# Order of GpSimd's work: the context halves ahead of the root of x's variance, the last batch's coefficient ahead of its rows, and one row moved to VectorE

### What does this kernel compute?

```python
# x: (16, 512, 1024), ctx: (16, 512, 1024), mask: (16, 512)
scores = einsum('bsd,bmd->bsm', layernorm(x), ctx) / sqrt(1024)     # masked with -1e30
x1 = x + tanh(g_xattn) * (softmax(scores) @ ctx)
y0 = layernorm(x1)                                                  # over the 1024 features
xn = layernorm(y0) * gamma + beta
# each token picks one of 64 tiles of 16 features by the signs of xn (cluster, then tile)
u = clip((xn[slice] - tile_min) / (tile_max - tile_min + 1e-8), 0, 1 - 1e-6)   # min, max over all tokens
delta = (bases[tile, j, int(16 u)] + slopes[tile, j, int(16 u)] * frac) * output_scale[tile]
out = x1 + tanh(g_ffn) * (y0 + delta placed in the token's slice)
```

### What was edited?

On GpSimd, `split_context` moves ahead of `x_rstd` in every step. In the step in which the last batch is at lag 1, `coefficient` moves ahead of `first_rows`. In the step in which the last batch is at lag 2, GpSimd norms row 0 only, and VectorE norms row 1 (R - 3) ahead of row 3.

```diff
@@ first_rows(st), GpSimd
-                    for i in range(R - 2):
+                    for i in range(R - 3 if last_at(st, 2) else R - 2):
                         nc.gpsimd.tensor_scalar(normed_rows(st, 2)[:, i, :], X[:, st.row_slot(2), i, :],
                                                 RR[:, 1, i:i + 1], NMR[:, i:i + 1], ALU.mult,
                                                 ALU.add).then_inc(normed, 1)
@@ step(st), GpSimd
                 x1_statistics(st)
+                if last_at(st, 1):
+                    coefficient(st)
                 first_rows(st)
-                coefficient(st)
+                if not last_at(st, 1):
+                    coefficient(st)
                 centre_context(st)
...
                 if not (last_at(st, 1) or last_at(st, 2)):
                     first_output(st)
+                split_context(st)
                 x_rstd(st)
-                split_context(st)
                 chain.end(st)
@@ last_row(st), VectorE
+                    if last_at(st, 2):
+                        nc.vector.tensor_scalar(normed_rows(st, 2)[:, R - 3, :], X[:, st.row_slot(2), R - 3, :],
+                                                RR[:, 1, R - 3:R - 2], NMR[:, R - 3:R - 2], ALU.mult,
+                                                ALU.add).then_inc(normed, 1)
                     nc.vector.tensor_scalar(normed_rows(st, 2)[:, i, :], X[:, st.row_slot(2), i, :], RR[:, 1, i:i + 1],
                                             NMR[:, i:i + 1], ALU.mult, ALU.add).then_inc(normed_last, 1)
```

### What does the profiler show before the change?

How to read it: one execution, slowest core, us unless ns; L and a number is a source line. 1 busy time by engine, 2 the same in 40 slices (tenths; PEclk the granted TensorE clock), 3 DMA queues, 4 the chain that set the end, 5 groups by cost and what they waited for, 6 DMA issues and landing times.

```text
span 588.5 us, 10858 instructions
## 1 busy us (share of the span) xinstructions
PE 459.7 (78%) x3576; PEld 368.3 (63%) x3576; DVE 488.4 (83%) x1087; ACT 372.4 (63%) x687; POOL 401.2 (68%) x525
## 2 busy tenths in 40 slices
PE   1999898989898898989898989898865774676400
PEld 1988687868686877878787868686853542222100
DVE  3339689898988989898989898988997588999990
ACT  1468396968687787768696968687664668223200
POOL 2124859787787878787879787787846530667784
PEclk9999799999999999999999999999995866768755
DMA  7741261725343453616181625333000000000083
GB/s 289 265 179 37 97 227 55 269 106 217 145 179 144 180 193 131 259 63 251 78 318 58 266 108 216 145 144 143 2 2 0 1 2 0 5 4 6 6 310 126
DMA packets 19386, 76.87 MB, mean 131 GB/s; under 512 B 6064, under 2 KB 7040, under 8 KB 17280
## 3 DMA queue, kind: packets, MB, share of 16 engines
q1 hardware_dynamic: 17376, 75.73, 33.8%
q0 software_dynamic: 1664, 0.43, 0.4%
q10 hardware_dynamic: 288, 0.00, 0.0%
HBM read 42.17 MB, written 33.98 MB: 129 GB/s over the span
## 4 chain that ended last, share of the span: by engine, by line
POOL 32%; DVE 27%; PE 21%; issue 15%; ACT 3%; DMA 1%; POOLq 1%; DVEq 0%; ACTq 0%
DVE ST L1384 7%; POOL CTXL L574 6%; POOL RR L592 5%; DVE X L1334 5%; POOL out_dram L702 4%; PE PS L987 4%; PE PS L1038 4%; POOL VAR L587 3%; DVE XH L1553 3%; POOL CTXH L572 3%; PE PS L1040 3%; PE PS L1039 3%; POOL WV L589 3%; PE PS L974 3%; DVE CAND L1417 2%
## 5 line engine op out<-in xcount | busy, mean ns | idle before, releaser
L974 PE MATMUL PS<-CT,XT 128*128 128x128 f32 x1024 | 136.5, 279 | 2.1 <-ACT XT L739 2.0
L739 ACT ACTIVATE SG<-PS,GB 128x512 f16<-128x512 f32 x128 | 98.6, 776 | 53.8 <-PE PS L987 52.7
L974 PEld LDWEIGHTS PS<-CT,XT 128*128 128x128 f32 x1024 | 123.9, 191 | 8.6 <-ACT XT L739 4.8
L1334 DVE SCALAR_TENSOR_TENSOR X<-PS,COEF,X 128x512 f32<-128x512 f32 x128 | 92.1, 738 | 37.8 <-PE PS L1040 34.2
L987 PE MATMUL PS<-IDENT,XH 128*128 128x128 f32 x512 | 80.4, 282 | 22.4 <-issue 17.3
L1365 DVE COPY_PREDICATED XH<-KBITS,XH 128x1024 f32<-128x1024 int32 (+2 forms) x192 | 88.9, 534 | 3.3 <-DVE XH L1365 0.2
L987 PEld LDWEIGHTS PS<-IDENT,XH 128*128 128x128 f32 x512 | 62.4, 144 | 42.1 <-issue 28.7
L803 ACT ACTIVATE JUNK<-X 128x1024 bf16<-128x1024 f32 x64 | 67.3, 1051 | 30.1 <-DVE X L1334 30.1
L1384 DVE BATCH_NORM_STATS2 ST<-X 128x6 f32<-128x512 f32 x128 | 81.7, 682 | 4.0 <-DMA X<-in_x_dram 4.0
L702 POOL DMA_INDIRECT out_dram<-XH,IDX x52 | 61.5, 1182 | 32.8 <-DVE XH L1563 18.2
L739 ACT ACTIVATE XT<-PS 128x512 f32<-128x512 f32 x128 | 74.2, 600 | 15.1 <-PE PS L953 13.4
(11 more groups left out here) (166 smaller groups left out, 910.0 us busy)
## 6 DMA issues: line engine op xcount, KB each, us to landing
X<-in_x_dram SPq DMA_DIRECT2D x16, 2048.0 KB, 8.1
out_dram<-X SPq DMA_DIRECT2D x64, 512.0 KB, 2.9
CTX<-in_ctx_dram SPq DMA_DIRECT2D x16, 512.0 KB, 5.6
out_dram<-XH,IDX POOLq DMA_INDIRECT x52, 2.1
SLOPE<-L_ffn_spline_slopes_dram SPq DMA_DIRECT2D x1, 64.0 KB, 4.7
XN<-_L_ffn_spline_bases_dram SPq DMA_DIRECT2D x1, 64.0 KB, 2.2
XN<-L_ffn_spline_slopes_dram SPq DMA_DIRECT2D x1, 64.0 KB, 2.2
G<-in_g_xattn_dram ACTq DMA_DIRECT2D x1, 0.5 KB, 2.8
```

Source lines behind the costliest of these rows:

```text
L739: nc.scalar.activation(out, source, function, **more).then_inc(bank_free, 1)
L974: mm = nc.tensor.matmul(keys[:, i, :], XT[:, c % 4, i * P:(i + 1) * P], CT[:, c, :], start=False, stop=(c == NC - 1 and i == R - 1))
L1334: nc.vector.scalar_tensor_tensor(X[:, k, i, cols], OB[n % 2], COEF[:, i:i + 1], X[:, k, i, cols], ALU.mult, ALU.add, accum_out=OSUM[:, i, ...
```

### How fast was the old version?

| | before |
|---|---|
| time, median of 3 runs | 592.5 us |
| profiled execution: own time / span of the trace | 590.35 us / 588.5 us |
| mean granted TensorE clock, share of full | 0.91 |
| PE / PE weight loads busy | 459.7 us (78%) / 368.3 us (63%) |
| DVE (VectorE) busy | 488.4 us (83%) |
| ACT (ScalarE) busy | 372.4 us (63%) |
| POOL (GpSimd) busy | 401.2 us (68%) |
| chain that ended last, by engine | POOL 32%, DVE 27%, PE 21%, issue 15%, ACT 3% |

### What was predicted before the run?

The prediction took a loop through GpSimd to set the steady step, with TensorE's 1.53 us idle time capping the gain: 592.5 - 19.5 (15 steps of 1.3 us) - 3 (ending) = 570 us, range 562 to 582.

### What happened to the run time?

New time over old: 0.946, so faster.

| | before | after |
|---|---|---|
| time, median of 4 runs | 592.06 us (589.5 to 594.13) | 560.4 us (557.68 to 561.42) |
| profiled execution: own time / span | 590.35 / 588.5 us | 561.42 / 559.1 us |
| mean granted TensorE clock | 0.91 | 0.92 |
| PE / DVE / ACT / POOL busy, us | 459.7 / 488.4 / 372.4 / 401.2 | 447.2 / 461.4 / 370.5 / 396.9 |

The time is 0.946 of before, with a 95% interval of 0.9408 to 0.9512: 31.7 us less, where 22.5 us had been forecast.

A forecast was written before the change was run, and what follows sets the result against it.

The forecast's parts named there:

- the whole 3.64 us is not gained: Steady steps: moving the halves off GpSimd's loop gains less than their 3.64 us, since the next waits stand close behind.
- the wait that was named: Steady steps: the mean of squares also needs ScalarE's last square, ending near 414.0 us, so statistics gain about 1.5 us.
- 1.3 us a step: Steady steps: expected gain per step, with TensorE able to give back at most its 1.53 us idle before the normed rows.
- VectorE's bias would shrink and bring the gather forward: VectorE in each step: bias of 1.91 us beside the low half shrinks; gather and low probabilities come earlier by about as much.
- The forecast's way to a slower kernel: Low half stretches VectorE's readout additions, root late: about 1.5 us a step lost, 592 or 596 us; slower by over 1%: 0.04.
- 15 equal steps of 1.3 us: All 15 steps in which statistics follow a split gain 1.3 us each, 19.5 us together.
- the sum: The forecast's addition over the whole kernel: 592.5 - 19.5 - 3 = 570 us.
- 3 us in the ending: Last steps: the coefficient's move and the row's move to VectorE together save 3 us.
- 2.0 to 2.5 us at the last batch's readouts: Last steps: the coefficient no longer stands behind two rows of 2.88 us together, saving 2.0 to 2.5 us.
- the gain would pass on: Ending: a chain into the spline tail and the scatters follows, so the 3 us saved should reach the end.
- The row on VectorE, put at 1 us: Last steps: moving one row of 1.44 us off GpSimd saves perhaps 1 us more ahead of TensorE's last turn.

### Why was the prediction wrong in size and right in its cause?

**The main cause.** The context halves used to stand on GpSimd between the root of x's variance and the statistics, 3.64 us in every step, while GpSimd had idled 2.67 us just before. Moving them into that idle time, with nothing else changed, took the kernel from 590.67 to 560.71 us. All else together gives 1.3 us when made alone (589.39 us). With the halves moved but GpSimd held up by two idle powers behind the root, where the halves had stood (581.17 us), the steady step is 27.4 us again, where it was 27.5 us before and 25.8 us after: the steps shorten because GpSimd comes to its statistics earlier.

**That the whole 3.64 us is not gained: right in the steady steps.** They fell from 27.5 to 25.8 us. In the changed kernel the mean of squares waits 0.89 us for ScalarE's last square, the wait that was named.

**1.3 us a step, since TensorE has only 1.53 us of idle time to give back: the term that was too small.** The step gave back 1.7 us. One wait of one engine was taken as the bound. Over two steps TensorE was busy for 49.88 of 55 us before (225 to 280 us of the trace), and for 49.33 of 51.7 us after (224 to 275.7 us). Per step that is 2.6 and 1.2 us of idle time, so 1.4 us came out of it, 1.15 us of them at the wait that was read and the rest at others; the other 0.3 us is in its busy time, whose ends are modelled. The two paths that lead to the rows agree with 1.7 us. Counted from the start of the last readout addition, GpSimd's factors were ready at 11.28 us before and at 9.46 us after, and VectorE's low probabilities at 11.23 and 9.40 us. From the timelines, before and then after:

```profile
411.42 0.75 DVE L1334 SCALAR_TENSOR_TENSOR X<-PS,COEF,X 128x512 f32<-128x512 f32 x1 [1.41 <-PE PS L1040]
421.96 0.69 DVE L1316 TENSOR_TENSOR PTL<-PR,PTH 128x512 fp32r<-128x512 f32 x1
422.13 0.57 POOL L597 TENSOR_SCALAR NMR<-MR 128x4 f32<-128x4 f32 x1 [0.19 <-POOL YA L596]
```
```profile
254.72 0.75 DVE L1341 SCALAR_TENSOR_TENSOR X<-PS,COEF,X 128x512 f32<-128x512 f32 x1 [1.41 <-PE PS L1043]
263.47 0.65 DVE L1323 TENSOR_TENSOR PTL<-PR,PTH 128x512 fp32r<-128x512 f32 x1
263.71 0.47 POOL L597 TENSOR_SCALAR NMR<-MR 128x4 f32<-128x4 f32 x1 [0.19 <-POOL YA L596]
```

**That VectorE's bias would shrink and bring the gather forward: right; what it was worth is not settled.** The bias fell from 1.91 to 0.16 us, and the low probabilities came earlier by 1.8 us. Without GpSimd's part that gives nothing in the steady steps: with GpSimd alone put back to its old time, by the two idle powers, the step is 27.4 us and VectorE waits 1.71 us for the factors (581.17 us for the kernel). Whether GpSimd's part gives the whole gain without VectorE's is not shown. With two more maxima ahead of the bias the kernel took 608.17 us, but its low probabilities were 3.1 us later than in the changed kernel, not the 1.8 us of before, as the gather also ran into GpSimd's rows and took 7.29 instead of 5.63 us. At the full clock those 3.1 us cost 1.8 us a step; if lateness costs one to one once its slack is used up, the slack is 1.3 us and the old lateness would cost about 0.5 us a step (an estimate from these numbers). So GpSimd's list is the limit that the runs show for the kernel before; that VectorE's path stood close behind it is argued from the times above.

On the standstill of the bias the Trainium skill says, in "SBUF — State Buffer", section "Who interferes with whom", that a VectorE instruction with two SBUF inputs contends with a GpSimd instruction that reads SBUF, and that this contention is an exclusive lock in which the order of issue decides who blocks. This case's traces agree: the bias (128x4, two SBUF inputs) ended at 414.73 us, the low half beside it at 414.71 us, and in the start a 128x8 subtraction took 2.31 us beside the low half, where the same instruction took 0.17 us without it. From the timelines (start, us, what): the low half and the subtraction in the kernel before, then the subtraction in the kernel after:

```profile
53.76 2.39 POOL L574 TENSOR_TENSOR CTXL<-CTX,CTXH 128x1024 fp32r<-128x1024 f32 x1 [0.55 <-POOL CTXH L572]
```
```profile
53.86 2.31 DVE L1217 TENSOR_TENSOR SIGN<-SIGN,SSUM 128x8 f32<-128x8 f32 x1
```
```profile
52.66 0.17 DVE L1220 TENSOR_TENSOR SIGN<-SIGN,SSUM 128x8 f32<-128x8 f32 x1
```

The forecast's way to a slower kernel was that the low half would stretch VectorE's readout additions as it had the bias. It did not come about: they took 738 ns in the mean before and after. By the same section of the Trainium skill a VectorE instruction with at most one SBUF input, outside the 2-port modes, does not contend with GpSimd; the additions have one input in PSUM, and the trace agrees.

**15 equal steps of 1.3 us: wrong for the first two, and the largest part of the miss.** The stretches up to the first statistics and from there to the second gave 8.4 us, where the sum had 2.6. In the first, GpSimd's factors were ready 11.43 us behind the start of the last readout addition before and 7.34 us after, so all of the 3.64 us was gained there. GpSimd was not busy ahead of the root, so the halves fit into idle time with room to spare (7.09 us were left idle ahead of the second root in the changed kernel) and the root was not late. The step behind ran before at the lower TensorE clock, after a wait of 2.23 us for GpSimd's rows, and at the full one after. The same stage before and after (us, busy time and instructions of PE, PEld, DVE, ACT and POOL, granted clock, DMA share, GB/s):

```profile
68.00:74.00 6.00, 6.00 (x33) 4.67 (x33) 3.22 (x8) 3.08 (x5) 4.72 (x4) 0.54 0.65 261
```
```profile
68.00:74.00 6.00, 5.96 (x52) 4.79 (x51) 4.04 (x14) 5.94 (x11) 5.54 (x5) 1.00 0.83 284
```

TensorE was busy all through both, with 33 instructions in one and 52 in the other. 0.7 us of the 4.66 us lies ahead of anything that was changed, in when GpSimd's first context could start (26.22 and 25.49 us), and is no gain of the change. By the same count the 14th to the 15th power gave 2.86 us where the sum had 1.3: no outputs are made there, and GpSimd idled 8.12 us ahead of the root.

**3 us in the ending: too much.** The coefficient was moved ahead of two rows, for 2.0 to 2.5 us at the last batch's readouts. Made with the row's move but with the halves left, that stretch is 15.99 instead of 18.51 us, as forecast. Then the last stretch, from the powers of the last statistics to the end, took 125.86 instead of 123.78 us, and the whole was 1.3 us by the medians and 0.4 us by the two stretches. With the halves moved as well, the coefficient gave only 1.0 us at its place (17.95 without it, 16.91 us with it and both rows on GpSimd), and the last stretch was long either way (125.45 and 126.04 us). What failed is that the gain would pass on. Where the last stretch was long, TensorE was granted 0.50 to 0.76 of the full clock over its first 6 us (0.72 in the changed kernel), and the kernel before had 1.00 there. The run with two idle powers on GpSimd in every step has the same ending as the changed kernel, was granted 1.00 there, and its two stretches took 15.89 and 123.54 us: 2.9 us less than before, as forecast. No run set the clock by itself, and why it was granted less in the others stays open. The row on VectorE, put at 1 us, gave nothing that can be measured: with the row left on GpSimd the kernel took 558.84 us, against 560.4 us. TensorE waits there for ScalarE's row, which comes behind signs that ScalarE makes first, 1.07 us with the row moved and with it left. The kernel before had already only 0.36 us in it, as ScalarE's row ended at 470.15 us and GpSimd's second at 470.51 us.

By stretches, the sum had 1.3 + 1.3 + 15.6 + 1.3 + 3 = 22.5 us, and the trace has 4.66 + 3.73 + 19.24 + 2.86 - 1.09 = 29.4 us. What was missed is 5.8 us in the first two stretches, 3.6 in the steady steps and 1.6 in the step ahead of the ending, less 4.1 us that the ending did not give.

### What carries over to other kernels?

When an instruction leaves a loop, look beside it as well as behind it: a small instruction on another engine that ends with the large one next to it is a second price of the same instruction. Where two paths end together, as here, look whether the change shortens both. To tell them apart, hold up one path at a time by its old lateness, and check in the trace that this was the dose. Add up all idle time of the engine that will bound the step, not the one wait that the change removes, and size the first and last steps from their own rows, since they have other idle times. A gain ahead of the last stretch may not arrive: here 2.5 us had come down to 0.4 us at the end of the trace beside a lower granted clock, and 2.6 us had become 2.9 us where the clock was full.

### What did the runs show of the hardware that was not expected?

- Delay is not passed on one to one between VectorE and GpSimd. With its maximum made three times instead of once, VectorE was 1.45 us late, and that became 3.1 us at the end of its gather, since its predicated copies then met GpSimd's 128x1024 rows (7.29 against 5.63 us for the same 12). Small GpSimd instructions suffer in turn: the 128x4 variance took 0.20 us with no gather beside it, mostly 1.32 us with it before the change and 0.98 to 1.00 us after, and once 4.37 us.
- TensorE's clock at one place changed with the times of the work before it. Over the 6 us from the last power of the statistics it was granted 1.00 in the kernel before, 0.72 in the changed one, and 1.00 again with the same ending behind steps made longer by two idle powers on GpSimd. The order of the ending alone does not decide it.
